# A four-layer state-space kernel: the drive of the recurrence computed on GpSimd, and all transfers of the layers begun on SP

## The chip, the cores and the metric

The kernel runs on one core of one Trainium2 chip. Its engines are TensorE (PE), VectorE (DVE), ScalarE (ACT), GpSimd (POOL) and SyncE (SP, which here only begins transfers). The metric is the device time of one execution in microseconds; lower is better.

## The reference

Four times the input x (64 images, 2048 channels, 24 x 12 pixels) is normalised in groups, pooled to 9 tokens per image, sent through a selective state-space block, and the block's output is resized and added. The part that the change touches is the recurrence over the 9 tokens with 16 states for each of 1536 channels:

```python
delta = jax.nn.softplus(d_r @ dtproj_w + dtproj_b)
dA = jnp.exp(delta[..., None] * A)
dBu = delta[..., None] * Bp[:, :, None, :] * xc[..., None]

def step(s, t):
    dA_i, dBu_i, C_i = t
    s = dA_i * s + dBu_i
    y = jnp.einsum('bdn,bn->bd', s, C_i)
    return (s, y)
...
y = ys.transpose(1, 0, 2) + xc * D_param
y = y * jax.nn.silu(z)
out = y @ out_w
```

The "drive" is dBu: delta times u (u is xc) times B. The fourth layer computes the decay as 1 + delta A in place of the exponential.

## The kernel before

There are three phases: `statistics` reads x and reduces it to what the layers need; `layers` does the four layers on pooled data; `apply` reads x again and adds the resized result. Only `layers` is changed.

In `layers` the 64 images are two halves of 32 (TOK = 288 tokens each). A "slot" is one half in one layer, eight in all, with a first slot ahead (only the front of layer 0) and an ending behind. A slot has STEPS = 48 steps: 12 channel tiles m of 128 channels, by NQ = 4 groups q of NS = 4 states. While a slot runs its recurrence (`here`), the same steps also carry the other half: its output product and state update of the layer before (`back`), and its normalisation and input products (`front`). The lists BACK_STEP, PE_STEP, IN_STEP, Z_STEP and so on say by hand at which step each piece stands; each engine has its own program that walks through the steps, and semaphores tie them together.

A step of the recurrence on a tile of 128 x 1152 (4 states x 288 tokens), with the lines of the profile:

- ScalarE writes the decays to `dA` (2 buffers, L911).
- VectorE, once per m: `wt` = delta x u (L1086); per step the drive `st` = B x `wt` (L1090) into one of NST = 4 buffers, after TensorE has released the buffer (`sc_used`).
- VectorE: the scan s = dA s + drive in place (L1102), the product with C (L1106), and the halving sum (L1112). In the program the drive of step n + 1 stands between scan n and product n.
- TensorE sums the remaining two states into `y_ps` with identity matmuls (`state_sum`, L811) and releases the buffer; VectorE applies D and the gate once per m (`gated`, L1121, L1126).

Transfers: SP begins the weights, a ring of two buffers `wring`, each chunk once the product that used its buffer is finished (L644). GpSimd does no arithmetic; it begins the transfers of the state in quarters (`lds` from and to `s_scratch`), of the pooled statistics (`ld` from `pr_scratch`), of the vectors (`vec`), and in `spread` the broadcast of B and C to 128 partitions (`bc`), all through L654.

Of the kernel before, what the change touches and what calls it, by code (L numbers as in the profile page):

```python
# [7 lines left out]
ALU = mybir.AluOpType  # L8
# [5 lines left out]
P = 128  # L14
# [122 lines left out]
class Plan:  # L137
# [4 lines left out]
    def __init__(self, back, here, front):  # L142
        self.steps = []
        for n in range(STEPS):
            todo = []
            if back:
                todo += [("out", j) for j in on(n, BACK_STEP)]
            if here:
                todo += [("dt", m) for m in on(n, DT_STEP) if m >= MT]
            if front:  # L150
                todo += [("pe", m) for m in on(n, PE_STEP)]
                todo += [("in", i) for i in on(n, IN_STEP)]
                todo += [("xp", i) for i in range(2) if n == XP_STEP]
# [7 lines left out]
        self.chunk = {e: i for i, e in enumerate(self.chunks)}  # L161

        assert len(self.chunks) % 2 == 0

# [321 lines left out]
def layers(nc, sb, ps, sem, con_d, vec_d, pe_d, in_d, xp_d, dt_d, out_d, pr_d, s_d, bc_d, cperp):  # L486
# [70 lines left out]
    pool_steps = sem("pool_steps")  # L557
    own_d, own_a = sem("dve_own"), sem("act_own")

    ident = con[:, C_ID:C_ID + P]  # L560
# [54 lines left out]
    with nc.Block() as block:  # L615
        @block.sync
        def _(sp):
            def finished(t, e):
# [4 lines left out]
                return mm_done, t.made(kind, i + (kind in ("in", "z")))  # L623

            def run(t):
                plan = t.plan
                for n, e in enumerate(plan.chunks):
                    kind, i = e
                    if e == ("xp", 0):

                        if t.here is not None:
                            sp.wait_ge(mm_done, t.made("dt", KI - 1))
                        sp.dma_start(dtw[:], row(dt_d, t.front, 0)).then_inc(dtw_full, 16)

                    if n >= 2:
                        sp.wait_ge(*finished(t, plan.chunks[n - 2]))
                    elif plan is ENDING:
                        sp.wait_ge(mm_done, t.products + t.rounds - 2 * (1 - n))
                    elif plan is not FIRST:
                        sp.wait_ge(xp_done, 2 * t.s + n + 1)  # L640
# [3 lines left out]
                    sp.dma_start(wring[:, n % 2, 0:src.shape[1]], src).then_inc(w_full[n % 2], 16)  # L644
            each_slot(run, sp.Fori)

        @block.gpsimd
        def _(pool):
            pool.dma_start(con[:], con_d).then_inc(con_full, 16)

            def move(dst, src):

                pool.sem_inc(pool_steps, 1)
                return pool.dma_start(dst, src)  # L654

            def load_s(h, c):
                move(lds[:, c % 2, :], s_d[h, c]).then_inc(s_full[c % 2], 16)

            def load_pr(h, c):
                for a, buf in ((1, ldp[c % 2]), (0, ldr[c % 2])):  # L660
                    move(buf.rearrange("p (g n) -> p g n", n=PACK),
                         pr_d[h * HG:(h + 1) * HG, :, a, c * PACK:(c + 1) * PACK].rearrange("g p n -> p g n")
                         ).then_inc(pr_full[c % 2], 16)

            def state(t, s, h):

                front = t.front is not None
                if front:

                    if t.back is not None:  # L670
                        pool.wait_ge(yhat_ready, FREE + s - 1)
                    src = vec_d[t.front] if isinstance(t.front, int) else vec_d[bass.ds(t.front, 1)].rearrange("a p n -> (a p) n")
                    move(vec[:, h, :], src).then_inc(vec_full, 16)
                load_s(h, 0)
                load_s(h, 1)
                if front:

                    if t.here is not None:
                        pool.wait_ge(h_ready, s)
                    load_pr(h, 0)  # L680
                    load_pr(h, 1)
                for c in range(CHUNKS):
                    if t.back is not None:

                        for k, uses in enumerate(t.used("out", c * JC + JC - 1)):
                            pool.wait_ge(mm_free[k], FREE + uses)
                        move(s_d[h, c], lds[:, c % 2, :]).then_inc(s_stored[c % 2], 16)

                        pool.wait_ge(s_stored[c % 2], ((s - 2) * 2 + c // 2 + 1) * 16)
                    if front:  # L690

                        pool.wait_ge(r_sum, s * CHUNKS + c + 1)
                        pool.wait_ge(ge_done, s * CHUNKS + c + 1)
                    if c + 2 < CHUNKS:
                        load_s(h, c + 2)
                        if front:
                            load_pr(h, c + 2)

            def spread(s, h):

                pool.wait_ge(dbc_ready, s + 1)
                move(bc_d[h], dbc[RANK:DBC, :]).then_inc(bc_stored, 16)
                pool.wait_ge(bc_stored, (s + 1) * 16)
                for q in range(NQ):

                    if not isinstance(s, int) or s > 0:
                        pool.wait_ge(sc_ready, s * STEPS - NQ + q + 1)
                    for a in range(2):
                        r = slice(a * STATE + q * NS, a * STATE + (q + 1) * NS)
                        move(bc[:, r, :], bc_d[h, r, :].unsqueeze(0).broadcast_to([P, NS, TOK])).then_inc(bc_full[q], 16)  # L710

            def run(t):
                state(t, t.s + 1, 1 - t.h)
                if t.front is not None:
                    spread(t.s + 1, 1 - t.h)
            each_slot(run, pool.Fori)

        @block.tensor
# [231 lines left out]
        def _(dve):  # L950
# [120 lines left out]
                if n == STEPS - 1:  # L1071
                    step_sizes(s, h, 0)

            def drive(s, h, n):

                m, q = n // NQ, n % NQ
                tile = slice(m * TOK, (m + 1) * TOK)
                u, delta = us[:, h, :], xy[:, h, :]
                if n == 0:
                    dve.wait_ge(u_ready, s + 1)  # L1080
                if n % (MT * NQ) == 0:
                    dve.wait_ge(delta_ready, FREE + s * GROUPS + n // (MT * NQ) + 1)
                if m == 0:
                    dve.wait_ge(bc_full[q], (s + 1) * 32)
                if q == 0:
                    o.link(dve.tensor_tensor(wt[:], delta[:, tile], u[:, tile], ALU.mult))  # L1086
                v = st[:, n % NST, :].rearrange("p (n t) -> p n t", t=TOK)

                dve.wait_ge(sc_used[n % NST], FREE + s * (STEPS // NST) + n // NST)
                dve.tensor_tensor(v, bc[:, q * NS:(q + 1) * NS, :],  # L1090
                                  wt[:].unsqueeze(1).broadcast_to([P, NS, TOK]), ALU.mult).then_inc(driven, 1)

            def recurrence(s, h, n):

                q = n % NQ
                if n == 0:
# [40 lines left out]
            def run(t):  # L1137
# [23 lines left out]
            per = 5 + 4 + 2 + 7 + 2 + KI + KI + STEPS + KI + 9 * (KI // MT) - 1  # L1161
            each_slot(run, lambda a, b: o.loop(a, b, HALVES * per))


# [197 lines left out]
```

## Time and profile before

| | |
|---|---|
| median of 3 runs | 4938.25 us (4935.72 to 4939.27) |
| span of the profiled execution | 4974.4 us (no duration of its own is given beside it) |
| TensorE busy | 3813.0 us, 77% |
| VectorE busy | 4158.1 us, 84% |
| ScalarE busy | 1465.6 us, 29% |
| GpSimd busy | 169.4 us, 3% |
| slots' recurrences | from about 1000 us to 4077 us of the span |

The profile is of one execution. Its engines are given by busy time; a mean clock of TensorE of 0.836 of full speed was granted over the span. Times in the rows are counted from the start of the span. A busy TensorE is not TensorE at its peak, since matmuls are pipelined and their ends modelled.

### The profile page before, as it was taken

How to read it: one execution, taken by the hardware profiler on the slowest of the kernel's cores; microseconds unless marked ns; L12 is line 12 of the kernel's file. 1: busy time of each engine (PE TensorE's matmuls, PEld its weight loads, DVE VectorE, ACT ScalarE, POOL GpSimd, SP SyncE). 2: the span in 40 equal slices, each digit the busy share in tenths (PEclk: the TensorE clock that was granted, in tenths of full speed). 3: DMA queues.
4: the chain of work that ended last, by engine and by line, in shares of the span. 5: the costliest groups of instructions: out<-in, count | busy, mean ns of one | idle time of the engine just before them, and what ended most of it. 6: DMA issues, size and time to landing. Idle time of an engine off the chain costs nothing. (4 is left out here: it accounts for less than half of the span.)

```text
span 4974.4 us, 42822 instructions
## 1 busy us (share of the span) xinstructions
PE 3813.0 (77%) x13890; PEld 2851.6 (57%) x13890; DVE 4158.1 (84%) x4259; ACT 1465.6 (29%) x2513; POOL 169.4 (3%) x271
## 2 busy tenths in 40 slices
PE   7667673757688688778779769769868557999998
PEld 6555552535466466556557547547646336676776
DVE  7999995299999999989999999999999971465555
ACT  5444450233333343333334333333333310000000
POOL 0000000000010010010000000000000000000000
PEclk9888885868899889989989889889889768587787
DMA  6545542231152153243144134224214106999998
GB/s 272 242 183 220 227 181 91 82 117 62 51 195 92 51 180 103 65 150 114 69 146 136 66 126 144 69 102 162 88 53 160 57 26 232 366 394 407 397 404 372
DMA packets 104491, 827.66 MB, mean 166 GB/s; under 512 B 12104, under 2 KB 14280, under 8 KB 73512
## 3 DMA queue, kind: packets, MB, share of 16 engines
q1 hardware_dynamic: 60560, 535.02, 28.8%
q0 software_dynamic: 34528, 139.41, 8.1%
q10 hardware_dynamic: 9216, 151.00, 7.1%
q8 instruction: 85, 1.39, 0.1%
q14 instruction: 102, 0.84, 0.1%
HBM read 641.06 MB, written 184.32 MB: 166 GB/s over the span
## 5 line engine op out<-in xcount | busy, mean ns | idle before, releaser
L1102 DVE TENSOR_TENSOR_SCAN st<-dA,st 128x1152 f32<-128x1152 f32 x384 | 979.5, 2551 | 6.6 <-ACT dA L911 3.8
L911 ACT ACTIVATE dA<-xy,neg_a 128x256 f32<-128x256 f32 x1536 | 649.6, 496 | 826.4 <-DVE st L1102 822.4
L732 PE MATMUL mm_ps<-us,wring 128*128 128x288 f32 x3072 | 788.1, 416 | 73.2 <-DVE us L1133 61.8
L732 PEld LDWEIGHTS mm_ps<-us,wring 128*128 128x128 f32 x3072 | 598.6, 195 | 250.5 <-issue 59.0
L732 PE MATMUL mm_ps<-hid,wring 128*128 128x288 f32 x2304 | 629.9, 432 | 132.3 <-ACT hid L879 57.1
L1256 PE MATMUL acc<-ap_spread,turned 72*128 72x288 f32 x2048 | 674.9, 507 | 49.9 <-DVE xa L1296 38.8
L367 PE MATMUL sums<-xb,st_con 128*128 128x288 f32 x2048 | 535.0, 426 | 205.2 <-DMA xb<-x_dram 205.2
L811 PE MATMUL y_ps<-st,con 128*128 128x288 f32 x1536 | 489.1, 448 | 209.9 <-DVE st L1112 209.8
L732 PEld LDWEIGHTS mm_ps<-hid,wring 128*128 128x128 f32 x2304 | 464.2, 203 | 283.8 <-issue 86.3
L1256 PEld LDWEIGHTS acc<-ap_spread,turned 72*128 72x128 f32 x2048 | 493.9, 242 | 226.5 <-DVE xa L1296 42.4
L1296 DVE TENSOR_TENSOR xa<-xa,acc 128x1152 f32<-128x1152 f32 x256 | 346.0, 1354 | 329.6 <-PE acc L1256 329.6
L367 PEld LDWEIGHTS sums<-xb,st_con 128*128 128x128 f32 x2048 | 410.0, 201 | 329.8 <-issue 211.5
L1090 DVE TENSOR_TENSOR st<-bc,wt 128x1152 f32<-128x1152 f32 x384 | 514.2, 1339 | 8.2 <-PE y_ps L811 3.2
L1106 DVE TENSOR_TENSOR st<-st,bc 128x1152 f32<-128x1152 f32 x384 | 518.9, 1351 | 0.3
L811 PEld LDWEIGHTS y_ps<-st,con 128*128 128x128 f32 x1536 | 310.3, 208 | 342.8 <-DVE st L1112 187.9
L732 PE MATMUL mm_ps<-xy,wring 128*128 128x288 f32 x1536 | 399.5, 421 | 93.1 <-DVE xy L1025 93.1
L732 PEld LDWEIGHTS mm_ps<-xy,wring 128*128 128x128 f32 x1536 | 303.5, 198 | 183.3 <-issue 74.2
L382 ACT ACTIVATE junk<-xb 128x2304 f32<-128x2304 f32 x128 | 271.6, 2122 | 164.9 <-DMA xb<-x_dram 158.3
L1112 DVE TENSOR_TENSOR st<-st 128x576 f32<-128x576 f32 x384 | 291.0, 758 | 13.2
L859 ACT ACTIVATE ld<-ld 128x1152 f32<-128x1152 f32 x32 | 37.2, 1163 | 405.6 <-DVE ld L1002 405.6
L767 PE MATMUL ln_ps<-us,wring 128*80 128x288 f32 x192 | 67.3, 524 | 112.2 <-DVE us L1069 112.2
L984 DVE TENSOR_TENSOR lds<-lds,mm_ps 128x288 f32<-128x288 f32 x128 | 57.6, 450 | 108.9 <-PE mm_ps L732 107.2
(157 smaller groups left out, 2959.7 us busy)
## 6 DMA issues: line engine op xcount, KB each, us to landing
xb<-x_dram SPq DMA_DIRECT2D x64, 2304.0 KB, 13.9
xa<-x_dram SPq DMA_DIRECT2D x64, 2304.0 KB, 15.6
out_dram<-xa ACTq DMA_DIRECT2D x64, 2304.0 KB, 14.5
wring<-outw_dram SPq DMA_DIRECT2D x128, 768.0 KB, 4.3
wring<-inp_dram SPq DMA_DIRECT2D x96, 768.0 KB, 4.4
wring<-pe_dram SPq DMA_DIRECT2D x48, 1024.0 KB, 4.9
ld<-pr_scratch POOLq DMA_DIRECT2D x64, 576.0 KB, 7.5
bc<-bc_scratch POOLq DMA_DIRECT2D x64, 576.0 KB, 8.5
```

The source lines that it names most:

```text
L367: ins = pe.matmul(sums[:, i % 2, c, 0:JC * 6 * W], con[:, C_ID:C_ID + P], v[:, c, :, k, :], start=(k == 0), stop=(k == 3))
L382: act.activation(junk[:, 0:half], xb[:, i, n * half:(n + 1) * half], ACT.Square, accum_out=sumsq[:, bass.ds(g * QB + i, 1), n:n + 1]).then ...
L732: ins = pe.matmul(mm_ps[:, k, 0:TOK], lhs(n), rhs(n), start=(n == 0), stop=(n == ksteps - 1))
L767: ins = pe.matmul(xp_ps[0:DBC, 0:TOK], w[:, n * DBC:(n + 1) * DBC], us[:, hf, m * TOK:(m + 1) * TOK], start=(m == 0), stop=(m == KI - 1))
L811: ins = pe.matmul(y_ps[:, m % 2, 0:TOK], ident, st[:, n % NST, t * TOK:(t + 1) * TOK], start=(q == 0 and t == 0), stop=(q == NQ - 1 and t ...
L911: ins = act.activation(v, d, func, bias=bias, scale=neg_a[:, h, a:a + 1])
L1090: dve.tensor_tensor(v, bc[:, q * NS:(q + 1) * NS, :], wt[:].unsqueeze(1).broadcast_to([P, NS, TOK]), ALU.mult).then_inc(driven, 1)
L1102: dve.tensor_tensor_scan(buf, dA[:, n % NDA, :], buf, 0.0, ALU.mult, ALU.add).then_inc(dA_free[n % NDA], 1)
L1106: o.done(dve.tensor_tensor(v, v, bc[:, STATE + q * NS:STATE + (q + 1) * NS, :], ALU.mult))
L1112: dve.tensor_tensor(v[:, 0:NS // 2], v[:, 0:NS // 2], v[:, NS // 2:NS], ALU.add).then_inc(sc_ready, 1)
L1256: ins = pe.matmul(acc[:, c % 2, j, 0:PIX], turned[:, (c * JC + j) * P:(c * JC + j + 1) * P], spread[:, i, :], start=True, stop=True)
L1296: dve.tensor_tensor(v, v, acc[:, c % 2, :, 0:PIX], ALU.add).then_inc(acc_read, 1)
```

## The change

On VectorE, `drive` is taken out: the program of a step there is scan, product with C, halving. On GpSimd, `drive` is the whole program: for each m, `wt` = delta x u, then four products of B and `wt` into `st`, each after the release of its buffer. The instructions, shapes and buffers are the same (4 for `st`, 1 for `wt`). Everything that GpSimd began before is now begun by SP, in one queue with the weights: `load_first` (state and statistics) ahead of the third chunk of weights, `store_s` and `load_next` ahead of the weights whose step comes after theirs, and `spread` (B and C) at the slot's end. `after` is a wait of SP. `plan.at` gives the step of each chunk.

```diff
+            def after(signal, value):
+                sp.wait_ge(signal, value)
+                sp.sem_inc(sp_steps, 1)
...
+            def store_s(t, s, h, c):
+                for k, uses in enumerate(t.used("out", c * JC + JC - 1)):
+                    after(mm_free[k], FREE + uses)
+                sp.dma_start(s_d[h, c], lds[:, c % 2, :]).then_inc(s_stored[c % 2], 16)
+            def load_next(t, s, h, c):
+                if t.back is not None:
+                    after(s_stored[c % 2], ((s - 2) * 2 + c // 2 + 1) * 16)
+                if t.front is not None:
+                    after(r_sum, s * CHUNKS + c + 1)
+                    after(ge_done, s * CHUNKS + c + 1)
+                if c + 2 < CHUNKS:
+                    load_s(h, c + 2)
+                    if t.front is not None:
+                        load_pr(h, c + 2)
...
             def run(t):
...
                 for n, e in enumerate(plan.chunks):
                     kind, i = e
+                    if n == 2 and t.back is not None:
+                        load_first(t, s, h)
+                    if n >= 2:
+                        state_upto(t, s, h, plan.at[n - 2], done)
...
+                state_upto(t, s, h, STEPS, done)
+                if t.front is not None:
+                    spread(s, h)
...
         @block.gpsimd
         def _(pool):
...
+            def drive(s, h, n):
+                m, q = n // NQ, n % NQ
...
+                if q == 0:
+                    if n > 0 or not isinstance(s, int) or s > 0:
+                        pool.wait_ge(driven, s * STEPS + n)
+                    pool.tensor_tensor(wt[:], delta[:, tile], u[:, tile], ALU.mult).then_inc(wt_ready, 1)
+                    pool.wait_ge(wt_ready, s * KI + m + 1)
+                v = st[:, n % NST, :].rearrange("p (n t) -> p n t", t=TOK)
+                pool.wait_ge(sc_used[n % NST], FREE + s * (STEPS // NST) + n // NST)
+                pool.tensor_tensor(v, bc[:, q * NS:(q + 1) * NS, :],
+                                   wt[:].unsqueeze(1).broadcast_to([P, NS, TOK]), ALU.mult).then_inc(driven, 1)
...
             def recurrence(s, h, n):
                 q = n % NQ
-                if n == 0:
-                    drive(s, h, 0)
...
                 dve.tensor_tensor_scan(buf, dA[:, n % NDA, :], buf, 0.0, ALU.mult, ALU.add).then_inc(dA_free[n % NDA], 1)
-                if n + 1 < STEPS:
-                    drive(s, h, n + 1)
+                if n < NQ:
+                    dve.wait_ge(bc_full[q], (s + 1) * 32)
                 dve.wait_ge(dA_free[n % NDA], FREE + s * (STEPS // NDA) + n // NDA + 1)
                 o.done(dve.tensor_tensor(v, v, bc[:, STATE + q * NS:STATE + (q + 1) * NS, :], ALU.mult))
```

On VectorE, two steps within a slot stand like this before (L1102 is the scan, L1086 writes `wt`, L1090 is the drive, L1106 the product with C, L1112 the halving):

```order
L1102 SCALAR_TENSOR_TENSOR st<-dA,st 128x1152
L1086 TENSOR_TENSOR wt<-xy,us 128x288
L1090 TENSOR_TENSOR st<-bc,wt 128x1152
L1106 TENSOR_TENSOR st<-st,bc 128x1152
L1112 TENSOR_TENSOR st<-st 128x576
L1102 SCALAR_TENSOR_TENSOR st<-dA,st 128x1152
L1090 TENSOR_TENSOR st<-bc,wt 128x1152
L1106 TENSOR_TENSOR st<-st,bc 128x1152
L1112 TENSOR_TENSOR st<-st 128x576
```

and the same two steps now (L1125 scan, L1129 product with C, L1135 halving):

```order
L1125 SCALAR_TENSOR_TENSOR st<-dA,st 128x1152
L1129 TENSOR_TENSOR st<-st,bc 128x1152
L1135 TENSOR_TENSOR st<-st 128x576
L1125 SCALAR_TENSOR_TENSOR st<-dA,st 128x1152
L1129 TENSOR_TENSOR st<-st,bc 128x1152
L1135 TENSOR_TENSOR st<-st 128x576
```

The rows of `wt` and of the drive are gone, and the product with C follows its scan directly. On GpSimd, the last part of a slot stood like this before (B and C, then the next slot's vectors, state and statistics):

```order
L654 DMA bc_scratch<-dbc 32x288
L703 REGISTER_ALU
L707 ISA
L654 DMA bc<-bc_scratch 128x1152 x2
L707 REGISTER_ALU
L654 DMA bc<-bc_scratch 128x1152 x2
L707 REGISTER_ALU
L654 DMA bc<-bc_scratch 128x1152 x4
L654 DMA vec<-vec_dram 128x282
L654 DMA lds<-s_scratch 128x1152 x2
L654 DMA ld<-pr_scratch 128x8x144 x4
```

and a slot's program there now begins with these rows, of which each m repeats the last four:

```order
L742 ISA
L744 REGISTER_ALU
L747 REGISTER_ALU
L748 TENSOR_TENSOR wt<-xy,us 128x288
L749 ISA
L753 TENSOR_TENSOR st<-bc,wt 128x1152 x4
L747 REGISTER_ALU
L748 TENSOR_TENSOR wt<-xy,us 128x288
L749 REGISTER_ALU
L753 TENSOR_TENSOR st<-bc,wt 128x1152 x4
```

No transfer is left there. On SP, at the boundary of two slots, the rows are now these (L697 is `bc`, L725 the weights, L634 `lds`, L638 `ld`, L655 `vec`; L623 are parts of the waits):

```order
L689 DMA bc_scratch<-dbc 32x288
L623 REGISTER_ALU
L623 ISA
L697 DMA bc<-bc_scratch 128x1152 x2
L623 REGISTER_ALU
L697 DMA bc<-bc_scratch 128x1152 x2
L623 REGISTER_ALU
L697 DMA bc<-bc_scratch 128x1152 x4
L623 ISA
L725 DMA wring<-outw_dram 128x1536
L623 REGISTER_ALU
L725 DMA wring<-outw_dram 128x1536
L634 DMA lds<-s_scratch 128x1152 x2
```

Before, the two rows of `outw_dram` followed those of `xp_dram` directly, with only the wait for the product of the input projection between; now the scratch copy of B and C and its eight broadcasts stand ahead of them, the last of which wait for the last steps of the slot.

## Rows read from the trace of the kernel before

**Rows 1.** The page: the span, and section 1 with busy time, share and instructions.
```profile
span 4974.4 us, 42822 instructions
...
PE 3813.0 (77%) x13890; PEld 2851.6 (57%) x13890; DVE 4158.1 (84%) x4259; ACT 1465.6 (29%) x2513; POOL 169.4 (3%) x271
```

**Rows 2.** Stretch, length; PE, PEld, DVE, ACT, POOL busy us (instructions); clock; DMA.
```profile
1775.00:2150.00 375.00, 305.36 (x1179) 230.39 (x1179) 357.44 (x334) 131.92 (x262) 11.62 (x17) 0.91 0.31 104
...
4075.00:4974.00 899.00, 812.65 (x2688) 611.89 (x2688) 431.03 (x396) 0.00 (x0) 16.21 (x24) 0.76 0.88 358
```

**Rows 3.** Waits of VectorE in the layers: total us, times, longest.
```profile
DVE us L1069 <- ACT xy L891: 24.7, 7, 3.7
DVE lds L984 <- PE mm_ps L732: 19.0, 11, 3.6
DVE rexp L1050 <- PE ln_ps L799: 16.9, 7, 2.7
...
DVE st L1102 <- ACT dA L911: 3.8, 3, 1.3
```

**Rows 4.** Groups of VectorE's instructions: busy us, mean ns, idle before.
```profile
L1102 DVE TENSOR_TENSOR_SCAN st<-dA,st 128x1152 f32<-128x1152 f32 x384 | 979.5, 2551 | 6.6 <-ACT dA L911 3.8 <-DVE us L1126 2.3
L1106 DVE TENSOR_TENSOR st<-st,bc 128x1152 f32<-128x1152 f32 x384 | 518.9, 1351 | 0.3
L1090 DVE TENSOR_TENSOR st<-bc,wt 128x1152 f32<-128x1152 f32 x384 | 514.2, 1339 | 8.2 <-PE y_ps L811 3.2
...
L1112 DVE TENSOR_TENSOR st<-st 128x576 f32<-128x576 f32 x384 | 291.0, 758 | 13.2
...
L1086 DVE TENSOR_TENSOR wt<-xy,us 128x288 f32<-128x288 f32 x96 | 41.7, 435 | 8.8 <-issue 6.9 <-DMA bc<-bc_scratch 1.9
```

**Rows 5.** VectorE in order of time: start us, us, instruction.
```profile
1701.76 2.55 DVE L1102 TENSOR_TENSOR_SCAN st<-dA,st 128x1152 f32<-128x1152 f32 x1
...
1705.48 1.35 DVE L1106 TENSOR_TENSOR st<-st,bc 128x1152 f32<-128x1152 f32 x1
...
1759.65 2.56 DVE L1102 TENSOR_TENSOR_SCAN st<-dA,st 128x1152 f32<-128x1152 f32 x1 [0.19 <-DVE us L1126]
1762.24 1.36 DVE L1106 TENSOR_TENSOR st<-st,bc 128x1152 f32<-128x1152 f32 x1
...
1795.71 0.43 DVE L1086 TENSOR_TENSOR wt<-xy,us 128x288 f32<-128x288 f32 x1
1796.18 1.36 DVE L1090 TENSOR_TENSOR st<-bc,wt 128x1152 f32<-128x1152 f32 x1
```

**Rows 6.** VectorE's groups with one operand in PSUM, in one slot (1773 to 2156 us).
```profile
L984 DVE TENSOR_TENSOR lds<-lds,mm_ps 128x288 f32<-128x288 f32 x16 | 7.2, 449 | 2.3 <-PE mm_ps L732 2.1
L1064 DVE SCALAR_TENSOR_TENSOR us<-mm_ps,half_cw,us 128x256 f32<-128x256 f32 x12 | 5.8, 484 | 0.4
L1062 DVE SCALAR_TENSOR_TENSOR us<-mm_ps,half_cw,us 128x256 f32<-128x256 f32 x12 | 5.7, 479 | 0.2
L1121 DVE SCALAR_TENSOR_TENSOR us<-us,vec,y_ps 128x288 f32<-128x288 f32 x11 | 5.6, 507 | 0.0
...
L1149 DVE SCALAR_TENSOR_TENSOR zs<-zs,mm_ps 128x288 f32<-128x288 f32 x12 | 4.9, 449 | 0.1
```

**Rows 7.** A slot boundary in order of time on three engines; landing times of bc.
```profile
1764.96 1.05 POOL L654 DMA_DIRECT2D bc<-bc_scratch  x2 [0.21 <-issue]
...
1753.09 28.57 SPq L644 DMA_DIRECT2D wring<-outw_dram  x3
...
1773.61 13.51 PE L732 MATMUL mm_ps<-us,wring 128*128 128x288 f32 x48 [7.93 <-DVE us L1133]
...
1790.24 7.77 PE L732 MATMUL mm_ps<-us,wring 128*128 128x288 f32 x24 [2.15 <-DMA wring<-outw_dram]
...
1786.73 0.45 DVE L984 TENSOR_TENSOR lds<-lds,mm_ps 128x288 f32<-128x288 f32 x1
...
DMA to landing us min/median/max: 4.0/8.5/12.6
```

More of the change, by code:

```diff
@@ L161, in __init__ @@
         self.chunk = {e: i for i, e in enumerate(self.chunks)}
+        self.at = [n for n, todo in enumerate(self.steps) for e in todo if e in self.chunk]
         assert len(self.chunks) % 2 == 0
@@ L617, in _ @@
         def _(sp):
+            sp.dma_start(con[:], con_d).then_inc(con_full, 16)
+            def after(signal, value):
+                sp.wait_ge(signal, value)
+                sp.sem_inc(sp_steps, 1)
             def finished(t, e):
@@ L623, in finished, with load_s, load_pr @@
                 return mm_done, t.made(kind, i + (kind in ("in", "z")))
+            def load_s(h, c):
+                sp.dma_start(lds[:, c % 2, :], s_d[h, c]).then_inc(s_full[c % 2], 16)
+            def load_pr(h, c):
+                for a, buf in ((1, ldp[c % 2]), (0, ldr[c % 2])):
+                    sp.dma_start(buf.rearrange("p (g n) -> p g n", n=PACK),
+                                 pr_d[h * HG:(h + 1) * HG, :, a, c * PACK:(c + 1) * PACK].rearrange("g p n -> p g n")
+                                 ).then_inc(pr_full[c % 2], 16)
@@ new lines, in load_first @@
+            def load_first(t, s, h):
+                load_s(h, 0)
+                load_s(h, 1)
+                if t.front is not None:
+                    if t.here is not None:
+                        after(h_ready, s)
+                    load_pr(h, 0)
+                    load_pr(h, 1)
+                    if t.back is not None:
+                        after(yhat_ready, FREE + s - 1)
+                    src = vec_d[t.front] if isinstance(t.front, int) else vec_d[bass.ds(t.front, 1)].rearrange("a p n -> (a p) n")
+                    sp.dma_start(vec[:, h, :], src).then_inc(vec_full, 16)
@@ new lines, in store_s @@
+            def store_s(t, s, h, c):
[3 more added lines that the diff above has]
+            def load_next(t, s, h, c):
+                if t.back is not None:
+                    after(s_stored[c % 2], ((s - 2) * 2 + c // 2 + 1) * 16)
[6 more added lines that the diff above has]
+                        load_pr(h, c + 2)
@@ new lines, in state_upto, with spread @@
+            def state_upto(t, s, h, step, done):
+                for c in range(CHUNKS):
+                    if ("store", c) not in done and step >= CHUNK_STEP[c]:
+                        done.add(("store", c))
+                        if t.back is not None:
+                            store_s(t, s, h, c)
+                    if ("next", c) not in done and step >= SUM_STEP[c]:
+                        done.add(("next", c))
+                        load_next(t, s, h, c)
+            def spread(s, h):
+                after(dbc_ready, s + 1)
+                sp.dma_start(bc_d[h], dbc[RANK:DBC, :]).then_inc(bc_stored, 16)
+                after(bc_stored, (s + 1) * 16)
+                for q in range(NQ):
+                    if not isinstance(s, int) or s > 0:
+                        after(sc_ready, s * STEPS - NQ + q + 1)
+                    for a in range(2):
+                        r = slice(a * STATE + q * NS, a * STATE + (q + 1) * NS)
+                        sp.dma_start(bc[:, r, :], bc_d[h, r, :].unsqueeze(0).broadcast_to([P, NS, TOK])).then_inc(bc_full[q], 16)
@@ L629, in run @@
                     if e == ("xp", 0):
                         if t.here is not None:
[L632 removed]
+                            after(mm_done, t.made("dt", KI - 1))
                         sp.dma_start(dtw[:], row(dt_d, t.front, 0)).then_inc(dtw_full, 16)
                     if n >= 2:
[L636 removed]
+                        after(*finished(t, plan.chunks[n - 2]))
                     elif plan is ENDING:
[L638 removed]
+                        after(mm_done, t.products + t.rounds - 2 * (1 - n))
@@ L644, in run @@
                     sp.dma_start(wring[:, n % 2, 0:src.shape[1]], src).then_inc(w_full[n % 2], 16)
+                state_upto(t, s, h, STEPS, done)
+                if t.front is not None:
+                    spread(s, h)
             each_slot(run, sp.Fori)
@@ L648, in _ @@
         def _(pool):
[L649 to L710, printed above, removed]
+            def drive(s, h, n):
+                m, q = n // NQ, n % NQ
+                tile = slice(m * TOK, (m + 1) * TOK)
+                u, delta = us[:, h, :], xy[:, h, :]
+                if n == 0:
+                    pool.wait_ge(u_ready, s + 1)
+                if n % (MT * NQ) == 0:
+                    pool.wait_ge(delta_ready, FREE + s * GROUPS + n // (MT * NQ) + 1)
+                if m == 0:
+                    pool.wait_ge(bc_full[q], (s + 1) * 32)
+                if q == 0:
[7 more added lines that the diff above has]
+                                   wt[:].unsqueeze(1).broadcast_to([P, NS, TOK]), ALU.mult).then_inc(driven, 1)
@@ L712, in run @@
             def run(t):
-                state(t, t.s + 1, 1 - t.h)
-                if t.front is not None:
-                    spread(t.s + 1, 1 - t.h)
+                if t.here is not None:
+                    for n in range(STEPS):
+                        drive(t.s, t.h, n)
             each_slot(run, pool.Fori)
@@ L1160, in run @@
                     gated(t, s, h, KI - 1)
-            per = 5 + 4 + 2 + 7 + 2 + KI + KI + STEPS + KI + 9 * (KI // MT) - 1
+            per = 5 + 4 + 2 + 7 + 2 + KI + STEPS + KI + 9 * (KI // MT) - 1
             each_slot(run, lambda a, b: o.loop(a, b, HALVES * per))
```

25 lines of the change are left out of this document (6 added, 19 removed).

## The prediction

> **What bounds the kernel now.** I read the page first: of 4974.4 us VectorE is busy 84%, TensorE 77%, GpSimd 3% [rows 1]. Then the stretches. From about 1000 to 4077 us lie the recurrences of the layers; in 1775 to 2150 us, which is nearly one slot of 48 steps, VectorE is busy 357.44 of 375 us and TensorE 305.36; after 4075 us comes the last phase, which the change doesn't touch and which TensorE and the transfers fill [rows 2]. The waits of VectorE in the layers are small: the three largest are 24.7, 19.0 and 16.9 us over all eight slots, and it waited for the decays of ScalarE 3.8 us in all [rows 3]. So in the layers VectorE sets the end, and each microsecond that it loses or gains there counts until TensorE is the next bound, some 70 us per slot lower (375 - 305).
>
> **What is removed.** VectorE loses 384 products of the drive (1339 ns each, 514.2 us) and 96 products of delta and u (435 ns, 41.7 us) [rows 4]. These durations overlap at their ends, and what the path gets back is in the starts [rows 5]. In a step with the drive the scan begins at 1701.76 and the product with C at 1705.48, 3.72 us later. In the last step of a slot, where no drive stands between, it begins 2.59 us after the scan (1759.65 to 1762.24), since it must then wait for the scan's end. So a removed drive gives 1.13 us, not 1.34. A removed wt gives 0.47 us (1795.71 to 1796.18). Together 384 x 1.13 + 96 x 0.47 = 434 + 45 = 479 us.
>
> **What is added on GpSimd.** The same 384 and 96 products. The trace has no arithmetic of GpSimd on tiles, so I bound its price. From below: VectorE's 1339 ns for this very tile. From above: the slowest two-operand instruction of this width, the scan with 2551 ns [rows 4]. A processor with a program loop is nearer to the scan, which takes two turns for each element; I take 2.55 us for a drive and, in the same proportion, 0.83 us for a wt: 384 x 2.55 + 96 x 0.83 = 979 + 80 = 1059 us, that is 132 us per slot. At the lower end it is 514 + 42 = 556 us. Either fits beside a slot of 375 us, and four st buffers let GpSimd run up to three steps ahead, so the engine itself doesn't become the bound. The Trainium skill, GPSIMD Engine Reference, section "Performance versus the Vector engine", gives 4497 ns for 2048 elements of such a product, from which 1152 elements would be an estimated 2530 ns; by it the sum would be the same within 10 us.
>
> **What the two engines do to each other** decides the sign. Scan, product with C and halving all read two operands from SBUF [rows 4], and so would the drive on GpSimd. No row shows the two engines reading SBUF at once. The ends: they run side by side, and VectorE pays nothing of the 1059 us; or they take turns, an instruction each, and VectorE stands still for all of it except where it was idle or at an instruction with one operand in PSUM. Per slot the latter are 7.2 + 5.8 + 5.7 + 5.6 + 4.9 = 29 us [rows 6], and VectorE's idle time is about 12 us (the waits of [rows 3] and smaller ones, some 95 us over eight slots). A freed buffer starts a GpSimd instruction anywhere in a step, so it will not always fall into these 41 us; I take 15 us per slot as covered, 120 us in all (0 and 328 are the ends). I take the turns. The Trainium skill, SBUF — State Buffer, section "Who interferes with whom", says a VectorE instruction with two SBUF inputs contends with a GpSimd instruction that reads SBUF, and that for the shared pair of ports the second to come waits out the whole of the first. By that rule the taking of turns happens here, and this trace can't show it.
>
> **What moves in the queues.** Before, SP began only the weights, and GpSimd the state, the statistics' scratch and B and C. Now SP begins all, and what stands behind a waiting row waits with it. Two places. First the slot boundary: the weights of "out" 0 and 1 were begun at 1753.09 us, 20 us before TensorE used them at 1773.61. Now they stand behind the eight bc transfers, whose last two were begun at 1764.96 and which landed 8.5 us after issue in the median and at most 12.6 us [rows 7]. If the weights land about as late as those, that is at 1774 to 1779, up to 5 us after TensorE wants them. VectorE adds the first product only in step 1, at 1786.73, and the matmuls of one product take 6.8 us (half of 13.51), so it would come just in time, at 1786, and I count nothing; without that cover it would cost 7 x 5 = 35 us. Second, within a slot: four times a stored quarter must wait for VectorE's readout before the next weights are begun. TensorE waited for weights 2.2 us at such a place already [rows 7]; a delay of 2 us at each of 28 places, if VectorE had no slack, would be 56 us. With slower steps there is more slack, and I count 10 us for both, with 0 and 90 as ends. GpSimd is rid of the issues, 1.05 us for two of bc [rows 7], which hardly anyone waited for: nothing. The first slot and the last phase keep their work; the con transfer only changes its queue.
>
> **The sum.** The profiled execution has a span of 4974.4 us; no duration of its own is given beside it. It is 36 us longer than the median of the runs, 4938.25, and I add the difference of the terms to the median: 4938 - 479 + 1059 - 120 + 10 = 5408. The handover from engine to engine I leave at nothing, though each of some 480 could cost 0.1 us, 48 us; the scan as the price may be high by as much. I say 5400 us, 9% slower. The likeliest case's own range: 5150 (a GpSimd product of 2.0 us, 211 us less than assumed, with more of it covered) to 5600 (nothing covered, late weights: 4938 - 479 + 1059 + 90 = 5608); at the lower price of 1339 ns it would be 4938 - 479 + 556 - 60 + 10 = 4965.
>
> **The rivals.**
> 1. Side by side. For it: before, nothing shows GpSimd disturbed by VectorE, and 132 us of its work fit in a slot. Against: all the large instructions on both sides read two SBUF operands. VectorE's slot falls from 375 by 60 to 315 us, with TensorE's 305 just below [rows 2]; in-order waits between two engines so near to each other, and the queue of SP, would eat perhaps 15 us per slot. 4938 - 8 x 45 = 4578, range 4480 to 4720.
> 2. Shared in small pieces: both run, both slower, and VectorE pays about half of the 1059 us. 4938 - 479 + 530 - 40 = 4949, range 4750 to 5150. The change breaks even when VectorE pays 479 / 1059 = 45% of GpSimd's time; below that it gains.
> 3. The queue of SP becomes the bound although the engines don't disturb each other: each of the 28 stored quarters holds the weights back a whole step of 8 us: 4578 + 224 = 4802. For it: TensorE is in order and state_sum stands behind the product that waits. Against: two weight buffers, and a wait at such a place of only 2.2 us before.
>
> **How the numbers follow.** Turns 0.66, side by side 0.17, small pieces 0.12, SP's queue 0.05. That the drive is not moved is excluded, since the order of instructions shows it on GpSimd. A measurement of this kernel tells about 0.2% (10 us) from no change. Of the 0.12 of small pieces 0.05 are slower, 0.02 the same and 0.05 faster. Slower: 0.66 + 0.05 = 0.71; same 0.02; faster 0.17 + 0.05 + 0.05 = 0.27. The range must reach into the second rival and to the third: 4740 to 5600 leaves out nearly all of side by side (0.16) and a little of the turns (0.03). So 5400, between 4740 and 5600.
>
> **What the changed profile would show.** The scan would come 384 times as before, VectorE without L1090 and L1086, GpSimd busy near 1000 us with a drive of about 2.5 us. If turns are taken, either VectorE's scan, product and halving are stretched (the scan to up to 5 us) or idle time appears ahead of them; the sum of busy and idle in a slot rises to about 430 us. If not, the scan stays at 2.55, the product at 1.35, and the slot falls to 320 to 330 us. If the scan keeps its length but VectorE waits for L753 on GpSimd, GpSimd is late by itself. If SP's queue is to blame, TensorE's waits for wring grow from a few to tens of us per slot. The prediction is wrong if GpSimd reads SBUF beside VectorE unhindered, or if its product takes less than 1.5 us.

## The result: 5359.9 us, 8.2% slower

| | before | after |
|---|---|---|
| median of the runs | 4937.9 us (4 runs, 4935.7 to 4939.3) | 5359.9 us (4 runs, 5358.3 to 5360.6) |
| ratio after to before | | 1.082, 95% interval 1.078 to 1.087 |
| first to last scan begun | 1001.7 to 4063.1 us | 993.7 to 4489.1 us |

The change costs 422 us where 462 were forecast. The last row of the table compares the two profiles without the last phase, which took 45 us longer in the profiled execution of before than in that of after, at a lower granted clock (0.76 against 0.80 of full speed): executions of the kernel before come out near 4938 or near 4976 us, and the profiled one is of the second kind. The recurrences grew from 3061.4 to 3495.4 us, by 434.

The page after:

```profile
span 5356.6 us, 43265 instructions
...
PE 3835.3 (72%) x13890; PEld 2865.4 (53%) x13890; DVE 4565.6 (85%) x3779; ACT 1467.6 (27%) x2513; POOL 1513.0 (28%) x534
```

VectorE has lost 480 instructions (4259 to 3779) and yet is busy 4565.6 us where it was 4158.1 [rows 1]. GpSimd went from 169.4 to 1513.0 us. In the stretch that answers to the slot of [rows 2]:

```profile
1775.00:2150.00 375.00, 284.55 (x1072) 213.66 (x1072) 357.66 (x248) 117.86 (x228) 155.72 (x52) 0.85 0.33 111
```

VectorE is as full as before (357.66 of 375 us), but with 248 instructions in place of 334. Of the 334, 48 were drives and 11 were wt; without them it would be 275, so it also got less done. It waits for hardly anything; these are its waits in the layers, answering to [rows 3]:

```profile
DVE lds L1028 <- PE mm_ps L776: 33.5, 20, 2.7
...
DVE st L1125 <- ACT dA L955: 2.9, 4, 1.2
```

So GpSimd isn't late: for its results VectorE waited once, 3.7 us, as the row of the scan below says. The time is inside VectorE's own instructions. Its groups, answering to [rows 4] and [rows 6], and GpSimd's (busy us, mean ns, idle before):

```profile
L1125 DVE TENSOR_TENSOR_SCAN st<-dA,st 128x1152 f32<-128x1152 f32 x384 | 1092.6, 2845 | 15.8 <-issue 6.9 <-POOL st L753 3.7 <-ACT dA L955 2.9
L1129 DVE TENSOR_TENSOR st<-st,bc 128x1152 f32<-128x1152 f32 x384 | 936.6, 2439 | 14.6
L1135 DVE TENSOR_TENSOR st<-st 128x576 f32<-128x576 f32 x384 | 455.9, 1187 | 13.3
...
L1149 DVE SCALAR_TENSOR_TENSOR us<-us,zs 128x288 f32<-128x288 f32 x96 | 83.1, 866 | 4.7
...
L1028 DVE TENSOR_TENSOR lds<-lds,mm_ps 128x288 f32<-128x288 f32 x128 | 57.5, 449 | 123.1 <-PE mm_ps L776 121.6
...
L1144 DVE SCALAR_TENSOR_TENSOR us<-us,vec,y_ps 128x288 f32<-128x288 f32 x96 | 48.5, 505 | 2.4 <-PE y_ps L855 2.4
```

```profile
L753 POOL TENSOR_TENSOR st<-bc,wt 128x1152 f32<-128x1152 f32 x384 | 1308.4, 3412 | 1796.7 <-PE y_ps L855 1794.7
L748 POOL TENSOR_TENSOR wt<-xy,us 128x288 f32<-128x288 f32 x96 | 174.0, 1812 | 408.3 <-DVE xy L1035 343.8 <-DMA bc<-bc_scratch 57.4
```

The scan was 2551 ns and is 2845, the product with C 1351 and 2439, the halving 758 and 1187, the gate (L1149, both tensors in SBUF, the memory that both engines read) 458 and 866. The two groups with one tensor in SBUF and one in PSUM, where TensorE leaves its products, are as before: L1028 449 (449), L1144 505 (507). The same instructions by their shortest, median and longest (ns):

```profile
L753 POOL TENSOR_TENSOR st<-bc,wt x384: 2608/3180/4980, 991.1 to 4474.2; 128x1152 f32<-128x1152 f32 x192
L1125 DVE TENSOR_TENSOR_SCAN st<-dA,st x384: 2541/2550/4998, 993.7 to 4489.1; 128x1152 f32<-128x1152 f32 x192
L1129 DVE TENSOR_TENSOR st<-st,bc x384: 1357/1769/3823, 998.8 to 4491.7; 128x1152 f32<-128x1152 f32 x192
L1135 DVE TENSOR_TENSOR st<-st x384: 757/758/3219, 1002.3 to 4493.1; 128x576 f32<-128x576 f32 x192
```

The shortest of each is the duration of before. The rest are longer by up to 2.5 us. Two steps show how; first VectorE, then GpSimd:

```profile
2006.87 2.55 DVE L1125 TENSOR_TENSOR_SCAN st<-dA,st 128x1152 f32<-128x1152 f32 x1
2009.45 3.61 DVE L1129 TENSOR_TENSOR st<-st,bc 128x1152 f32<-128x1152 f32 x1
2013.10 0.76 DVE L1135 TENSOR_TENSOR st<-st 128x576 f32<-128x576 f32 x1
...
2014.14 2.55 DVE L1125 TENSOR_TENSOR_SCAN st<-dA,st 128x1152 f32<-128x1152 f32 x1
2016.72 1.36 DVE L1129 TENSOR_TENSOR st<-st,bc 128x1152 f32<-128x1152 f32 x1
2018.11 3.07 DVE L1135 TENSOR_TENSOR st<-st 128x576 f32<-128x576 f32 x1
```

```profile
2007.16 4.69 POOL L753 TENSOR_TENSOR st<-bc,wt 128x1152 f32<-128x1152 f32 x1 [3.81 <-PE y_ps L855]
2017.28 3.29 POOL L753 TENSOR_TENSOR st<-bc,wt 128x1152 f32<-128x1152 f32 x1 [5.43 <-PE y_ps L855]
```

GpSimd issues a drive at 2007.16, while the scan runs (2006.87 to 2009.42). VectorE's product with C begins at 2009.45 but takes 3.61 us in place of 1.36. The rows fit together if GpSimd waited for the end of the scan and read first then, while the product stood for 2.25 us. In the next step the product (2016.72) had begun ahead of GpSimd's drive (2017.28), kept its 1.36 us, and the halving behind it stood for 2.31 us (3.07 less 0.76). Such a stand is called a hold below. GpSimd's own row shows the other side: its drive takes 4.69 us where it finds the scan running, and 2.61 at the least.

### The profile page after: what moved, and what is told of

It reads as the page before. It is cut to its first block and busy times, and to the rows that moved or that the text cites. A ratio compares the mean times of both kernels' runs of the same rounds, so it can differ in the third digit from the quotient of the medians.

```text
span 5356.6 us, 43265 instructions
## 1 busy us (share of the span) xinstructions
PE 3835.3 (72%) x13890; PEld 2865.4 (53%) x13890; DVE 4565.6 (85%) x3779; ACT 1467.6 (27%) x2513; POOL 1513.0 (28%) x534
## 5 line engine op out<-in xcount | busy, mean ns | idle before, releaser
L753 POOL TENSOR_TENSOR st<-bc,wt 128x1152 f32<-128x1152 f32 x384 | 1308.4, 3412 | 1796.7 <-PE y_ps L855 1794.7
L1125 DVE TENSOR_TENSOR_SCAN st<-dA,st 128x1152 f32<-128x1152 f32 x384 | 1092.6, 2845 | 15.8 <-issue 6.9
L1129 DVE TENSOR_TENSOR st<-st,bc 128x1152 f32<-128x1152 f32 x384 | 936.6, 2439 | 14.6
L776 PE MATMUL mm_ps<-hid,wring 128*128 128x288 f32 x2304 | 648.3, 441 | 165.9 <-ACT hid L923 69.5
L1279 PE MATMUL acc<-ap_spread,turned 72*128 72x288 f32 x2048 | 634.3, 484 | 53.7 <-DVE xa L1319 42.6
L776 PEld LDWEIGHTS mm_ps<-hid,wring 128*128 128x128 f32 x2304 | 479.1, 210 | 324.0 <-issue 104.2
L1279 PEld LDWEIGHTS acc<-ap_spread,turned 72*128 72x128 f32 x2048 | 468.9, 230 | 214.7 <-DVE xa L1319 45.8
L1135 DVE TENSOR_TENSOR st<-st 128x576 f32<-128x576 f32 x384 | 455.9, 1187 | 13.3
L748 POOL TENSOR_TENSOR wt<-xy,us 128x288 f32<-128x288 f32 x96 | 174.0, 1812 | 408.3 <-DVE xy L1035 343.8
L843 PE MATMUL ln_ps<-ld,con 128*128 128x288 f32 x192 | 76.7, 572 | 154.3 <-ACT ld L912 127.4
```

Source lines behind the costliest of these rows:

```text
L748: pool.tensor_tensor(wt[:], delta[:, tile], u[:, tile], ALU.mult).then_inc(wt_ready, 1)
L753: pool.tensor_tensor(v, bc[:, q * NS:(q + 1) * NS, :], wt[:].unsqueeze(1).broadcast_to([P, NS, TOK]), ALU.mult).then_inc(driven, 1)
L776: ins = pe.matmul(mm_ps[:, k, 0:TOK], lhs(n), rhs(n), start=(n == 0), stop=(n == ksteps - 1))
L1135: dve.tensor_tensor(v[:, 0:NS // 2], v[:, 0:NS // 2], v[:, NS // 2:NS], ALU.add).then_inc(sc_ready, 1)
L1279: ins = pe.matmul(acc[:, c % 2, j, 0:PIX], turned[:, (c * JC + j) * P:(c * JC + j + 1) * P], spread[:, i, :], start=True, stop=True)
```

## The experiments

Each ratio is to runs of the kernel before on the same chip; two variants set against each other directly may come from two chips, where the shortest runs of the kernel before are within 3 us of each other (4935.7 to 4937.8). Where the layers are compared, it is by the time from the first to the last scan.

**The queue alone.** The drive stays on VectorE, GpSimd has no work in the layers, SP begins every transfer.

```diff
         @block.gpsimd
         def _(pool):
-            def drive(s, h, n):
...
+            pass
...
+            def drive(s, h, n):
```

> The queues of the changed kernel (SP begins every transfer of the layers) with the drive left on VectorE; GpSimd does nothing in the layers. Theory (the two engines take turns at SBUF, and the queue costs nothing): 4938 us, within 10, VectorE's scan at 2.55, product with C at 1.35 us. Rival (a good part of the 422 us comes from SP's one queue): 5000 us or more, with longer waits of TensorE for the weights.

Measured: 4929.8 us, ratio 0.995 (0.993 to 0.998). The scans:

```profile
L1120 DVE TENSOR_TENSOR_SCAN st<-dA,st x384: 2535/2550/2559, 992.3 to 4054.2; 128x1152 f32<-128x1152 f32 x192
```

The layers last 3061.9 us, against 3061.4: the single queue costs nothing in the slots, although TensorE waits more for the weights of "out" behind the slot boundary (11.3 us before, in six waits):

```profile
PE mm_ps L750 <- DMA wring<-outw_dram: 59.4, 9, 11.5
```

The whole gain is ahead of them: the first scan begins at 992.3 in place of 1001.7 us. Most of these 9.4 us are there from the start of the first slot: SP begins the first transfers of the statistics at 796.1, GpSimd began them at 798.8, and VectorE's first sum of them begins at 804.7 in place of 811.5. So the slowdown is all in the drive's move.

**GpSimd writes, but doesn't read.** The changed kernel, its drive replaced by a constant; the output isn't the reference's, and delta x u is left out.

```diff
-                    pool.tensor_tensor(wt[:], delta[:, tile], u[:, tile], ALU.mult).then_inc(wt_ready, 1)
...
-                pool.tensor_tensor(v, bc[:, q * NS:(q + 1) * NS, :],
-                                   wt[:].unsqueeze(1).broadcast_to([P, NS, TOK]), ALU.mult).then_inc(driven, 1)
+                pool.sem_inc(wt_ready, 1)
+                pool.memset(st[:, n % NST, :], 0.01).then_inc(driven, 1)
```

> The changed kernel, but GpSimd fills each st buffer with a constant (memset, the same 384 writes, waits and semaphores) in place of reading B and wt, and leaves wt out. Theory (what VectorE waits for is GpSimd's reading of SBUF): VectorE's instructions keep 2.55, 1.35 and 0.76 us and the time falls to about 4580 us (4480 to 4720), what the removed drives are worth. Rival (any GpSimd work beside VectorE, writes too, blocks it): the scan, product and halving stay stretched and the time is above 4800. Rival (the queue or GpSimd's lateness): near 5360.

Measured: 4714.1 us (four runs, 4691.9 to 4732.8), ratio 0.950 (0.945 to 0.956). The page's busy times, then the instructions (shortest, median, longest ns):

```profile
PE 3743.1 (79%) x13890; PEld 2817.2 (60%) x13890; DVE 3673.7 (78%) x3779; ACT 1464.9 (31%) x2513; POOL 435.0 (9%) x438
...
L747 POOL MEMSET st<- x384: 1047/1057/1062, 992.1 to 3810.1; 128x1152 f32 x192
L1118 DVE TENSOR_TENSOR_SCAN st<-dA,st x384: 2539/2550/2559, 995.1 to 3822.5; 128x1152 f32<-128x1152 f32 x192
L1122 DVE TENSOR_TENSOR st<-st,bc x384: 1357/1358/1361, 997.8 to 3825.1; 128x1152 f32<-128x1152 f32 x192
L1128 DVE TENSOR_TENSOR st<-st x384: 757/758/760, 999.1 to 3826.5; 128x576 f32<-128x576 f32 x192
```

Not one scan, product or halving is stretched, with 384 instructions of GpSimd beside them. VectorE runs the same 3779 instructions as in the changed kernel and is busy 3673.7 us where it was 4565.6: the difference, 892 us, is what GpSimd's reading cost it. The time is 646 us under that of the changed kernel. It doesn't fall to 4580: VectorE now waits for TensorE,

```profile
DVE lds L1021 <- PE mm_ps L769: 146.5, 69, 4.0
DVE ld L1068 <- PE mm_ps L769: 91.4, 28, 4.0
```

146.5 and 91.4 us where it was 19.0 [rows 3] and 11.4. From the first to the last scan VectorE's busy time fell by 482 us (2921.4 to 2439.2) and its idle time rose by 248 (140.0 to 388.2), so the layers shrink by 234 us (to 2827.4), not by the 360 of the side by side case. This is about what the change could have brought at most, were there no collision.

**A quarter of the drives.** GpSimd computes only the drives of the last state group, VectorE the others and `wt`.

```diff
+                    for m in range(KI):
+                        n = m * NQ + q
...
+                        pool.tensor_tensor(v, bc[:, q * NS:(q + 1) * NS, :],
+                                           wt[:].unsqueeze(1).broadcast_to([P, NS, TOK]), ALU.mult).then_inc(driven_p, 1)
...
+                if q == NQ - 1:
+                    dve.wait_ge(driven_p, s * KI + m + 1)
```

> The queues of the changed kernel; GpSimd computes only the drives of one state group of four (96 of 384), VectorE computes wt and the other 288. Theory of turns: each moved drive costs VectorE about 2.3 us of standing still and gives back 1.13, so 96 x 1.2 = 115 us, 5050 us (5000 to 5080). Rival (only a saturated GpSimd disturbs, a light one fits into gaps): 4938 - 108 = 4830.

Measured: 5023.3 us, ratio 1.017 (1.011 to 1.023). Against the queue alone that is 93.5 us for 96 drives, 0.97 us each; the whole change costs 430 us over the queue alone for 384, 1.12 us each with its wt. A lightly loaded GpSimd is no cheaper for VectorE:

```profile
L1138 DVE TENSOR_TENSOR_SCAN st<-dA,st 128x1152 f32<-128x1152 f32 x384 | 1036.5, 2699 | 8.9 <-ACT dA L941 6.4
L1144 DVE TENSOR_TENSOR st<-st,bc 128x1152 f32<-128x1152 f32 x384 | 568.9, 1481 | 3.6
```

(L1138 is the scan here, L1144 the product.) VectorE is busy 4263.0 us, where 4157.0 (the queue alone) less 96 x 1.13 would be 4049: 214 us of holds, 2.2 us for each drive, as in the whole change ((892 - 47) / 384, with 47 us for wt as worked out below). The cost goes with the count of drives.

**Extra work on GpSimd: a write, one read, two reads.** Three kernels with the drive on VectorE; GpSimd first fills the buffer, which the drive overwrites.

```diff
+                        pool.wait_ge(sc_used[n % NST], FREE + t.s * (STEPS // NST) + n // NST)
...
+                        pool.memset(st[:, n % NST, :], 0.0).then_inc(extra_done, 1)
...
+                dve.wait_ge(extra_done, s * STEPS + n + 1)
                 dve.tensor_tensor(v, bc[:, q * NS:(q + 1) * NS, :],
```

The second has `pool.tensor_copy` of a constant tensor in the memset's place, the third `pool.tensor_tensor` of two.

> The kernel of the first experiment (drive on VectorE, queue of SP) with extra work on GpSimd: before each drive it fills the st buffer with zeros (memset), which the drive then overwrites; 384 extra instructions that write SBUF and read nothing. Theory (only GpSimd's reads meet VectorE's second operand): 4938 us, within 20. Rival (writes collide too): each memset holds VectorE up for its length, 384 x 1 us or so, 5300.

> The same, but the extra instruction of GpSimd copies one tensor of constants into the st buffer: one SBUF operand read, 384 times. Theory (reading excludes VectorE's two-operand instructions for the whole of GpSimd's instruction): the time rises by 384 times the copy's length less what is covered, so 5250 to 5800 by a copy of 1.0 to 2.5 us. Rival (only two reads crowd the path): below 5050.

> The same, but the extra instruction of GpSimd is a product of two tensors of constants, as long as a drive, 384 times. Theory of turns: 384 x 2.3 = 880 us more, 5820 us (5650 to 5900). Rival (what was slow was the dependence of VectorE on GpSimd's results, not the reading): VectorE's large instructions keep their length and the time stays below 5100.

Measured: 4935.7 us (0.998, 0.995 to 1.002), 5224.4 us (1.055, 1.049 to 1.061) and 5808.4 us (1.173, 1.167 to 1.180). GpSimd's instruction, the scan and the product with C in each (shortest, median, longest ns):

```profile
L741 POOL MEMSET st<- x384: 1047/1057/1062, 799.9 to 4050.1; 128x1152 f32 x192
...
L1129 DVE TENSOR_TENSOR_SCAN st<-dA,st x384: 2541/2551/2559, 995.9 to 4065.6; 128x1152 f32<-128x1152 f32 x192
L1133 DVE TENSOR_TENSOR st<-st,bc x384: 1344/1352/1360, 999.7 to 4068.1; 128x1152 f32<-128x1152 f32 x192
```

```profile
L741 POOL COPY st<-con x384: 1145/1824/3486, 799.2 to 4337.6; 128x1152 f32<-128x1152 f32 x192
...
L1129 DVE TENSOR_TENSOR_SCAN st<-dA,st x384: 2535/2551/3539, 991.7 to 4354.1; 128x1152 f32<-128x1152 f32 x192
L1133 DVE TENSOR_TENSOR st<-st,bc x384: 1342/1351/2315, 995.4 to 4356.7; 128x1152 f32<-128x1152 f32 x192
```

```profile
L741 POOL TENSOR_TENSOR st<-con x384: 2598/3251/4882, 798.6 to 4881.7; 128x1152 f32<-128x1152 f32 x192
...
L1129 DVE TENSOR_TENSOR_SCAN st<-dA,st x384: 2537/2551/4992, 997.2 to 4899.9; 128x1152 f32<-128x1152 f32 x192
L1133 DVE TENSOR_TENSOR st<-st,bc x384: 1342/1351/3799, 1000.9 to 4902.4; 128x1152 f32<-128x1152 f32 x192
```

The memset leaves VectorE's longest at 2559 and 1360 ns. The copy lengthens the longest by 1.0 us, the product by 2.4. Over the memset kernel, on the same chip, that is 289 us for 384 copies, 0.75 each, and 873 us for 384 products, 2.27 us each. VectorE's busy time went from 4159.1 to 4454.7 and 4991.3 us: 0.77 us for each copy and 2.17 for each product. VectorE uses none of these results; it waits only until the extra instruction has left the buffer (37.9 us in the last), so it isn't the dependence. The first and the third came out as expected. The copy came out 26 us below its range: its read takes less (shortest 1145 ns) than was allowed.

**The drive in two and in four instructions.** The changed kernel, each drive split along the states.

```diff
-                pool.tensor_tensor(v, bc[:, q * NS:(q + 1) * NS, :],
-                                   wt[:].unsqueeze(1).broadcast_to([P, NS, TOK]), ALU.mult).then_inc(driven, 1)
+                for i in range(2):
+                    k = NS // 2
+                    ins = pool.tensor_tensor(v[:, i * k:(i + 1) * k, :], bc[:, q * NS + i * k:q * NS + (i + 1) * k, :],
+                                             wt[:].unsqueeze(1).broadcast_to([P, k, TOK]), ALU.mult)
+                ins.then_inc(driven, 1)
```

> The changed kernel with each drive on GpSimd split into two instructions of 576 elements. Theory (turns: GpSimd holds VectorE off by an instruction, whatever its length, so the sum of its reading time counts): about the same sum and a little more for 384 further starts, 5360 to 5450 us; VectorE's single stretched instructions wait at most about 1.3 us in place of 2.3. Rival (shorter instructions find more room beside VectorE's work with one SBUF operand): 5300 or less.

> Each drive on GpSimd split into four instructions of 288 elements. The split in two was 118 us faster than the changed kernel; its longest stretch of VectorE's product was 1.0 us against 2.25 before, so GpSimd's hold grows as 2.1 ns per element less some 0.15 us in each instruction that holds nothing. Theory of the held part: four holds of 0.45 us are 1.8 us against 2.1, so 384 x 0.3 = 115 us less again, about 5130 us (5080 to 5180). Rival (the gain came from one lucky fit of two pieces into VectorE's order, and more starts cost more): 5240 or more.

Measured: 5242.4 us (1.058, 1.053 to 1.064) and 5113.7 us (1.033, 1.026 to 1.039). The first expectation was a miss: the sum isn't the same. GpSimd's piece and VectorE's halving (L1138) in each:

```profile
L755 POOL TENSOR_TENSOR st<-bc,wt x768: 1392/2073/3717, 990.5 to 4357.4; 128x576 f32<-128x576 f32 x192
...
L1138 DVE TENSOR_TENSOR st<-st x384: 757/1835/1951, 999.5 to 4374.7; 128x576 f32<-128x576 f32 x192
```

```profile
L755 POOL TENSOR_TENSOR st<-bc,wt x1536: 782/1310/3059, 992.4 to 4242.4; 128x288 f32<-128x288 f32 x192
...
L1138 DVE TENSOR_TENSOR st<-st x384: 757/1232/1245, 1000.4 to 4248.0; 128x576 f32<-128x576 f32 x192
```

The halving is held for 1835 - 757 = 1.08 us by a piece of 576 elements and 1232 - 757 = 0.47 us by one of 288 (by the medians; 1.19 and 0.49 at the longest); a whole drive held it for 2.31 in the rows above (the longest hold of a product with C was 3823 - 1357 = 2.47). That is 2.31, 2 x 1.08 = 2.16, 4 x 0.47 = 1.90 us for a drive: of every GpSimd instruction some 0.3 us (2.61 - 2.31, 1.39 - 1.08, 0.78 - 0.47; 0.14 to 0.3 by the longest holds) holds nothing, and the more pieces, the more of GpSimd's own time lies beside VectorE. The second expectation held; the 1.0 and 2.25 us in it are typical holds, not the longest. VectorE's busy time fell from 4565.6 to 4446.5 and 4245.9 us, by 119 and 320; the shorter holds explain 384 x 0.15 = 58 and 384 x 0.41 = 157 of it. The other half is that fewer holds took effect: VectorE was held 892, 773 and 572 us (its busy time less the 3673.7 of the memset experiment), where all the holds of each kernel, wt's 47 us with them, add up to 934, 876 and 769. Why was not told apart; it may be that short pieces fall more often beside VectorE's idle time and its instructions with a PSUM operand. Four pieces are still 3.3% slower than before.

**What takes work off VectorE without that path.** The kernel before, the halving left to TensorE (four identity matmuls in place of two) in half of the steps, then in all.

```diff
-                for t in range(NS // 2):
+                states = NS if unhalved(q) else NS // 2
+                for t in range(states):
...
             def halve(n):
+                if unhalved(n % NQ):
+                    return
```

> The kernel before (drive on VectorE, old queues), but for two state groups of four the halving sum on VectorE is left out and TensorE sums all four states with four identity matmuls in place of two: 192 halvings fewer on VectorE, 384 more matmuls. Theory (VectorE's time sets the end of the layers and TensorE shares no SBUF path with it): 4938 - 192 x 0.68 = 4807 us (4790 to 4850), since TensorE's 305 + 20 us of a slot stay below VectorE's 375 - 16. Rival (TensorE is already as close a bound): 4900 or more.

> The kernel before with all 384 halvings left out on VectorE and TensorE summing four states in each step (768 more matmuls). Theory (VectorE is the bound until TensorE's time reaches it): VectorE 375 - 33 = 342, TensorE 305 + 40 = 345 us per slot, so the gain ends where both meet: 4938 - 8 x 22 = 4760 us (4700 to 4820). Rival (TensorE becomes the bound early, since it runs in order): no better than half the halvings moved, 4800 or more.

Measured: 4916.8 us (0.995, 0.991 to 0.998) and 4930.2 us (0.994, 0.991 to 0.997), the second no better than the first, both misses: the rival holds. The layers last 3039.4 and 3049.5 us where they lasted 3061.4. VectorE's instructions keep their length, but it waits for TensorE's products. Half:

```profile
DVE lds L989 <- PE mm_ps L736: 79.6, 49, 2.6
DVE ld L1036 <- PE mm_ps L736: 50.5, 27, 2.8
```

All:

```profile
DVE lds L989 <- PE mm_ps L736: 145.3, 56, 4.3
DVE ld L1036 <- PE mm_ps L736: 92.3, 28, 4.0
```

79.6 and 145.3 us where [rows 3] has 19.0. TensorE's 305 of 375 us left less room than the difference of the busy times says. The likely reason, not shown by itself, is that its program is in order and waits at each stage for VectorE and ScalarE.

**Both gains together.**

```diff
 # over the first experiment
+def unhalved(q):
+    return q % 2 == 1
...
```

> The first and the fourth experiment together: drive on VectorE, every transfer of the layers begun by SP, and half of the halving sums moved to TensorE. Each alone gave about 0.5%. If they add, 4905 us; rival (TensorE is now so near to VectorE that later weights in SP's one queue cost what it gains): 4920 or more.

Measured: 4903.5 us, ratio 0.993 (0.990 to 0.997). By the medians they add: 37 us together, 10 and 23 alone. This is the fastest version that computes the result, 0.7% under the kernel before.

## The prediction, point by point: where it was right and where not

- **What is removed, 479 us.** The scan's start to the product's is 2.58 us in the timeline above (2006.87 to 2009.45), as taken. Where the drive and wt are gone and nothing is stretched, VectorE's busy time is 483 us less (4157.0 with the queue alone, 3673.7 in the memset experiment). How much that would be worth by itself is 234 us in the layers, since TensorE then sets the pace; the forecast case never came to that point.
- **GpSimd's price, 2.55 and 0.83 us.** Shortest measured: 2.61 and 0.79 us. The slow end was the right one. It was chosen by the duration of a VectorE instruction, and no row tied GpSimd's time to that, so that it came within 0.06 us is partly luck. The figure of the Trainium skill, GPSIMD Engine Reference, section "Performance versus the Vector engine", is for an addition, not a product; scaled to 1152 elements it gave an estimated 2530 ns, 3% under the shortest product measured (2608). GpSimd's busy time, forecast near 1000 us, was 1513.0, since its instructions also stand for VectorE's (mean 3412 ns for the drive).
- **Turns, not side by side.** VectorE's remaining 3779 instructions are busy 3673.7 us when nothing stretches them (the memset experiment) and were busy 4565.6, 892 us more. Forecast: 1059 - 120 = 939. That GpSimd's reading does it is shown by four kernels: without its reads nothing is stretched (two with fills), and extra reads that nobody needs cost VectorE 0.77 us for each copy and 2.17 us for each product. The Trainium skill, SBUF — State Buffer, section "Who interferes with whom", has just this: a VectorE instruction with two SBUF inputs contends with a GpSimd instruction that reads SBUF, not with one that only writes. The runs agree, down to the memset's 0 us, the PSUM operand's 449 ns and the turn for a whole instruction; they add that some 0.3 us of GpSimd's instruction lies outside its turn.
- **120 us covered.** The net came out near by two errors against each other. 384 x 2.31 = 887 us of holds and some 47 for wt (96 x 0.49, its 0.79 less 0.3) make 934, and VectorE was held 892. So its idle time and its instructions with a PSUM operand covered some 42 us, not 120. But of GpSimd's 384 x 2.61 + 96 x 0.79 = 1078 us, 144 hold nothing (480 x 0.3), which I had counted as held. That 939 lies only 47 us from 892 is in part luck. Per slot VectorE's idle time was 17.6 us by [rows 2] (375 less 357.44), not 12.
- **The queue, 10 us.** Mis-sized in sign: it gained about 10 us (4929.8 against 4939.9), all of it in the first slot, which I had put at nothing. Within the slots the cover that I named held: with the queue alone TensorE waited 48 us more for the weights of "out" and VectorE lost nothing by it.
- **The sum.** 5408 against 5360. From the first to the last scan VectorE's busy time went down by 482 us for what was removed and up by 892 for the holds (to 3331.0), and its idle time rose by 24 (140.0 to 164.4): together the 434 us measured. Ahead of the first scan 8 us were gained. Against these the forecast had the holds 47 us and the queue 18 us too high (a cost of 10 for a gain of 8) and the gain from what is removed 3 us too low; the longer idle time, which it put at nothing with the handovers, cost 24; 4 us are left over.
- **The rivals.** Side by side (4578) is excluded by the stretched rows; even without any collision the kernel would have taken some 4714 us, so that rival's allowance of 15 us per slot for TensorE was too small by half: it was 31 (60 less 234 / 8). Small pieces (4949) is excluded by the single instructions. In the trace of the changed kernel 371 of VectorE's instructions stood for 1.7 us or more, 92 for 0.35 to 0.66 us, as wt would hold them, and 15 for some other time over 0.2 us; GpSimd ran 384 drives and 96 wt. SP's queue is excluded by the first experiment.

## What to carry to other kernels

Where VectorE is the bound, look at what stands beside the work before moving it to GpSimd. Here GpSimd's work read SBUF and nearly all VectorE instructions beside it had both operands in SBUF: each moved drive cost VectorE nearly its whole length on GpSimd (2.31 us) and gave back 1.13 us. The VectorE instructions with one operand in PSUM lost nothing. Look for this not in the waits, which stay empty, but in the durations: the same instruction with a shortest of 1357 and a longest of 3823 ns is standing for someone. Fills by GpSimd cost VectorE nothing here, and the transfers moved from GpSimd to SP without loss, as the waits in the queue had slack.

## What the runs showed of the hardware

A GpSimd memset of 128 x 1152 (1057 ns) never disturbed VectorE; a copy of that tile held it for 0.77 us on average (shortest duration of the copy 1.15), a product of two for 2.17 (shortest 2.60). The hold grows by 2.1 ns per element of a product ((2.31 - 1.08) / 576), and splitting the instruction in four shortened the whole kernel by 246 us although GpSimd's busy time rose from 1513.0 to 2638.5 us.
